# A two-layer graph kernel: second-layer norm with centred W2 and b2, variance from a sum of squares, and a reordered last stage

### Which function is being tuned?

```python
def _L0(h, src, dst, etype, norm, ...):              # N=50000 nodes, D=128, R=32 relations
    W_rel = einsum('rb,bdf->rdf', w_comp, weight)     # 8 bases
    agg = segment_sum(h[src] * norm, etype * N + dst) # 25000 edges are given
    return relu(einsum('rnd,rdf->nf', agg, W_rel) + h_bias + h @ loop_weight)

def _L1(x, (i, j), edge_attr, We, be, W1, b1, W2, b2, eps, gamma, beta):
    agg = segment_sum(x[j] + (edge_attr @ We + be), i)
    h = (1 + eps) * x + agg
    out = relu(h @ W1 + b1) @ W2 + b2
    mu, var = mean(out, -1), var(out, -1)             # the inner norm
    return (out - mu) * rsqrt(var + 1e-5) * gamma + beta

x = layernorm(x + _L0(x, ...))                        # layernorm without gamma and beta
x = layernorm(x + _L1(x, ...))                        # the outer norm
```

### What does the change do?

W2 and b2 have the mean of each of their rows over the output features subtracted, once, on VectorE ahead of the loops. The inner mean of a group's output is then zero, and its variance is the mean of the squares: ScalarE makes that with Square, a scale of 1/sqrt(128) and an accumulated output, which goes where bn_aggr put the variance; the squares themselves go to a tile that nothing reads. VectorE then multiplies the output in PSUM by the reciprocal root and by gamma in one instruction per tile, and `z` is gone. GpSimd's addition of beta additionally waits for VectorE's last instruction of the round before (`norm3`). The gathers are issued two rounds later, the sum of the edge messages, their store and the loads of windows and nodes one round later, and W1, W2 and the inner norm one round later; the orders of the work on SyncE, VectorE and ScalarE within a round change, and the waits for the stores of stage 2 move to the first load of rows on SyncE and are gone on ScalarE.

```diff

```

More of the change, by code:

```diff
@@ L119, in gnn_two_layers @@
         b2_rest = sb("b2_rest", [P, D])
+        w2_mean = sb("w2_mean", [P, 1])
+        b2_mean = sb("b2_mean", [P, 1])
         b2_part = sb("b2_part", [P, 3, D], bf16)
@@ L221, in gnn_two_layers @@
         act_t = sb("act_t", [P, 2, GP])
-        z = srcs[:, 0:2, :].bitcast(f32).rearrange("p s (t d) -> p s t d", t=T)
+        squares = srcs[:, 0, :].bitcast(f32).rearrange("p (t d) -> p t d", t=T)
         ea_t = sb("ea_t", [ED + 1, 2, 2 * P])
@@ L364, in gnn_two_layers @@
         xb3 = sem("xb3")
-        st3a = sem("st3a")
         mv3 = sem("mv3")
@@ L369, in gnn_two_layers @@
         norm3 = sem("norm3")
-        z3 = sem("z3")
+        squared3 = sem("squared3")
         scaled3 = sem("scaled3")
@@ L584, in _ @@
             for s in range(2):
-                sp.wait_ge(rows_stored[s], stored2(s))
                 sp.wait_ge(edges_scattered[s], 64 * len(range(s, EG, 2)))
@@ L592, in stage3 @@
             def stage3(k, u):
+                pk, pu, p, ok = node_group(k, u, 6 + LEAD)
+                if ok:
+                    if isinstance(p, int) and p == 0:
+                        for s in range(2):
+                            sp.wait_ge(rows_stored[s], stored2(s))
+                        for first in range(LEAD):
+                            sp.wait_ge(m2_stored[first], 16)
+                    ck, cu, c, ok = node_group(k, u, 6)
+                    if ok:
+                        sp.wait_ge(m2_stored[cu], 16 * (ck + 1))
+                        sp.sem_inc(wait_passed, 1)
+                    need(sp, sum3, p - U + 1)
+                    load_windows(1, p, mwin[:, pu, :, :], sum_rows, windows_loaded[pu])
+                    need(sp, xb3, p - U + 1)
+                    sp.sem_inc(wait_passed, 1)
+                    load_nodes(sp, pk, pu, x1_rows, nodes_loaded[pu])
+                ck, cu, c, ok = node_group(k, u, 5)
+                if ok:
+                    sp.wait_ge(m2_summed, c + 1)
+                    sp.sem_inc(wait_passed, 1)
+                    sp.dma_start(pairs_of(sum_rows[bass.ds(COMPACT + c * 2 * P, 2 * P), :]), m2[:, cu, :, 0:MC])\
+                        .then_inc(m2_stored[cu], 16)
+                if valid(k, u, NG, U):
+                    c = U * k + u
+                    need(sp, m2_stored[u], 16 * k)
+                    sp.sem_inc(wait_passed, 1)
+                    sp.dma_start(m2[:, u, :, D:M2C], pairs_of(edge_rows[bass.ds(c * 2 * P, 2 * P), :]))\
+                        .then_inc(edges_loaded[u], 16)
                 pk, pu, p, ok = node_group(k, u, 16)
@@ L599, in stage3 @@
                         sp.dma_start(rows, tiles).then_inc(rows_stored[pu % 2], 16)
[L600 to L625, removed]
             each(sp, NG, 16, stage3, U)
@@ L788, in stage3 @@
             def stage3(k, u):
-                ck, cu, c, ok = node_group(k, u, 1)
+                ck, cu, c, ok = node_group(k, u, 3)
                 if ok:
@@ L798, in stage3 @@
                             ).then_inc(x1_gathered[cu], 16)
-                pk, pu, p, ok = node_group(k, u, 12)
+                pk, pu, p, ok = node_group(k, u, 13)
                 if ok:
                     need(pool, y3, p - 2)
+                    need(pool, norm3, p)
                     pool.wait_ge(nodes_loaded[pu], rows_count(pk, pu, nodes2(pu)))
@@ L805, in stage3 @@
                         .then_inc(xb3, 1)
-            each(pool, NG, 12, stage3, U)
+            each(pool, NG, 13, stage3, U)
         @block.vector
@@ L846, in _ @@
             dve.wait_ge(consts_loaded, 16 * CONSTS)
+            dve.tensor_reduce(w2_mean[:, :], w2_sb[:, :], AX.X, ALU.add)
+            link(dve.tensor_reduce(b2_mean[:, :], b2_sb[:, :], AX.X, ALU.add))
+            dve.tensor_scalar(w2_mean[:, :], w2_mean[:, :], 1.0 / D, None, ALU.mult)
+            link(dve.tensor_scalar(b2_mean[:, :], b2_mean[:, :], 1.0 / D, None, ALU.mult))
+            dve.tensor_scalar(w2_sb[:, :], w2_sb[:, :], w2_mean[:, 0:1], None, ALU.subtract)
+            link(dve.tensor_scalar(b2_sb[:, :], b2_sb[:, :], b2_mean[:, 0:1], None, ALU.subtract))
             b2_left = b2_sb
@@ L1152, in stage3 @@
             def stage3(k, u):
-                in_k, in_u, inner, inner_ok = node_group(k, u, 12)
+                inner, inner_ok = node_group(k, u, 13)[2:]
                 out_k, out_u, outer, outer_ok = node_group(k, u, 14)
-                m = in_u % 2
-                o = bank[6 + m]
+                m = u % 2
                 if outer_ok:
-                    dve.wait_ge(z3, outer + 1)
+                    dve.wait_ge(rstd3, outer + 1)
                     need(dve, out_done, outer - 1)
[L1161 to L1165, removed]
-                    for j in range(T):
-                        ins = dve.bn_stats(st[:, m, j, :], o[:, j * D:(j + 1) * D])
-                    ins.then_inc(st3a, 1)
+                    for j in range(T):
+                        ins = dve.scalar_tensor_tensor(out=y[:, out_u % 2, j, :],
+                                                       in0=bank[6 + out_u % 2][:, j * D:(j + 1) * D],
+                                                       scalar=rstd[:, 1 - m, 1, j:j + 1], in1=gamma_sb[:, :],
+                                                       op0=ALU.mult, op1=ALU.mult)
+                    ins.then_inc(scaled3, 1)
+                ck, cu, c, ok = node_group(k, u, 4)
+                if ok:
+                    dve.wait_ge(eam3, c + 1)
+                    dve.wait_ge(x1_gathered[cu], 32 * (ck + 1))
+                    dve.tensor_tensor(m2[:, cu, :, 0:D], m2[:, cu, :, 0:D], m2_banks[cu % 2], ALU.add)\
+                        .then_inc(m2_summed, 1)
                 if outer_ok:
@@ L1171, in stage3 @@
                     dve.wait_ge(xb3, outer + 1)
-                    dve.tensor_tensor(y[:, m, :, :], y[:, m, :, :], xb[:, out_u % 3, :, :], ALU.add)\
+                    dve.tensor_tensor(y[:, out_u % 2, :, :], y[:, out_u % 2, :, :], xb[:, out_u % 3, :, :], ALU.add)\
                         .then_inc(y3, 1)
[L1174 to L1178, removed]
+                nk, nu, n, ok = node_group(k, u, 15)
+                if ok:
+                    dve.wait_ge(rows_stored[nu % 2], stored_before(nk, nu, stored2(nu % 2)))
+                    dve.wait_ge(norm3, n + 2)
+                    for j in range(DVE_TILES):
+                        ins = dve.tensor_scalar(res[:, nu % 2, j, :], y[:, nu % 2, j, :], rstd[:, 1 - m, 0, j:j + 1],
+                                                shift[:, 1 - m, 0, j:j + 1], ALU.mult, ALU.add)
+                    ins.then_inc(out_part, 1)
                 if outer_ok:
@@ L1181, in stage3 @@
                     for j in range(T):
-                        ins = dve.bn_stats(st2[:, m, j, :], y[:, m, j, :])
+                        ins = dve.bn_stats(st2[:, m, j, :], y[:, out_u % 2, j, :])
                     ins.then_inc(st3b, 1)
@@ L1187, in stage3 @@
                         ins = dve.bn_aggr(mv[:, m, 0, j, :], st2[:, m, j, :])
-                if inner_ok or outer_ok:
                     ins.then_inc(mv3, 1)
[L1190 to L1205, removed]
+                pk, pu, p, ok = node_group(k, u, 10)
                 if ok:
@@ L1211, in stage3 @@
                     dve.wait_ge(sd3, inner + 1)
-                    need(dve, z3, inner - 1)
-                    need(dve, out_done, outer - 1)
+                    need(dve, out_done, inner - 2)
                     dve.reciprocal(rstd[:, m, :, :], sd[:, m, :, :]).then_inc(rstd3, 1)
                     dve.wait_ge(rstd3, inner + 1)
-                    dve.scalar_tensor_tensor(out=shift[:, m, :, :].unsqueeze(3), in0=mv[:, m, :, :, 0:1],
-                                             scalar=-1.0, in1=rstd[:, m, :, :].unsqueeze(3),
+                    dve.scalar_tensor_tensor(out=shift[:, m, 0, :].unsqueeze(2), in0=mv[:, m, 0, :, 0:1],
+                                             scalar=-1.0, in1=rstd[:, m, 0, :].unsqueeze(2),
                                              op0=ALU.mult, op1=ALU.mult).then_inc(norm3, 1)
@@ L1397, in stage3 @@
             def stage3(k, u):
-                pk, pu, p, ok = node_group(k, u, 12)
+                pk, pu, p, ok = node_group(k, u, 13)
                 if ok:
                     s = pu % 2
-                    need(pe, z3, p - 1)
+                    need(pe, scaled3, p - 1)
                     pe.wait_ge(act3, p + 1)
@@ L1409, in stage3 @@
                     ins.then_inc(o3, 1)
-                pk, pu, p, ok = node_group(k, u, 11)
+                pk, pu, p, ok = node_group(k, u, 12)
                 if ok:
@@ L1417, in stage3 @@
                         .then_inc(mid3, 1)
-                pk, pu, p, ok = node_group(k, u, 10)
+                pk, pu, p, ok = node_group(k, u, 11)
                 if ok:
@@ L1452, in stage3 @@
                     ins.then_inc(ea3, 1)
-            each(pe, NG, 12, stage3, U)
+            each(pe, NG, 13, stage3, U)
         @block.scalar
```

(33 more changed lines are left out.)

### Where does the old version spend its time?

The page is one execution under the profiler, slowest core; times in us unless marked ns, Lnnn a source line. Parts: engine busy times, 40 slices in busy tenths (PEclk is TensorE's granted clock), DMA queues, the critical chain, the costliest instruction groups (busy, mean ns, idle before and its releaser), DMA issues.

```text
span 1781.5 us, 39282 instructions
## 1 busy us (share of the span) xinstructions
PE 1496.3 (84%) x8088; PEld 1006.0 (56%) x8088; DVE 1407.9 (79%) x5507; ACT 835.5 (47%) x2258; POOL 952.9 (53%) x1257
## 2 busy tenths in 40 slices
PE   0389999999999999968898898488888888888885
PEld 0345555555555555536666666376666666666663
DVE  0657666667766667758999999279999999999998
ACT  0023223223332223326666667156666666666667
POOL 4026556565655556627776776455555555555541
PEclk9978889888888888879999999599999999999998
DMA  5123222223322223229999998566666666666663
GB/s 94 27 57 79 60 59 59 58 62 68 66 59 60 59 59 69 50 65 240 256 265 257 259 261 225 121 168 174 173 173 172 171 172 172 171 172 173 173 168 88
DMA packets 436307, 236.54 MB, mean 133 GB/s; under 512 B 59726, under 2 KB 422255, under 8 KB 436208
## 3 DMA queue, kind: packets, MB, share of 16 engines
q1 hardware_dynamic: 314224, 155.07, 35.9%
q10 hardware_dynamic: 103168, 51.21, 10.0%
q0 software_dynamic: 18816, 29.33, 6.8%
HBM read 154.03 MB, written 81.46 MB: 132 GB/s over the span
## 4 chain that ended last, share of the span: by engine, by line
PE 38%; DVE 28%; issue 18%; ACT 5%; DMA 4%; ACTq 4%; SPq 2%; DVEq 1%; POOL 0%; POOLq 0%
PE bank L1273 23%; DVE st L1167 5%; DVE st L1182 4%; PE bank L1321 4%; DVE marks L1090 4%; PE bank L1300 2%; ACT act_t L1528 2%; DVE mv L1178 2%; DVE xg L1203 2%; DVE mv L1187 2%; DMA x_rows<-marks 2%; ACT marks L1499 2%; PE bank L1305 2%; ACTq L451 2%; DMA edge_out<-in_edge_attr 2%
## 5 line engine op out<-in xcount | busy, mean ns | idle before, releaser
L1273 PE MATMUL bank<-basis_sb,xg_t 128*128 128x512 f32 x784 | 444.7, 719 | 11.7 <-DVE msgs L928 11.7
L794 POOL DMA_INDIRECT xg<-x_rows,xg x196 | 200.0, 1020 | 292.5 <-DMA xg<-edge_rows 257.8
L1468 ACT ACTIVATE seeds<-bank,coef 128x128 f32<-128x128 f32 x588 | 167.5, 366 | 380.8 <-PE bank L1273 366.5
L928 DVE SCALAR_TENSOR_TENSOR msgs<-bank,coef,msgs 128x128 f32<-128x128 f32 x784 | 216.4, 343 | 84.0 <-PE bank L1273 84.0
L1273 PEld LDWEIGHTS bank<-basis_sb,xg_t 128*128 128x128 f32 x784 | 164.8, 221 | 194.0 <-issue 160.3
L705 POOL TENSOR_TENSOR seed_sum<-seeds 128x128 f32<-128x128 f32 x196 | 116.8, 599 | 273.5 <-ACT seeds L1468 243.4
L774 POOL DMA_INDIRECT edge_rows<-edge_now,place_now x196 | 202.0, 1031 | 90.9 <-issue 44.2
L1426 PE MATMUL bank<-self_diag,marks 128*128 128x128 f32 x784 | 162.7, 290 | 89.5 <-DVE marks L1090 89.4
L1560 ACT ACTIVATE srcs<-bank,shift,rstd 128x128 f32<-128x128 f32 x392 | 147.7, 457 | 191.6 <-DVE shift L1216 191.6
L690 POOL DMA_INDIRECT xg<-in_x,src_now x196 | 188.1, 960 | 86.5 <-issue 45.4
L1426 PEld LDWEIGHTS bank<-self_diag,marks 128*128 128x128 f32 x784 | 122.3, 195 | 166.0 <-DVE marks L1090 144.8
(11 more groups left out here) (172 smaller groups left out, 2842.6 us busy)
## 6 DMA issues: line engine op xcount, KB each, us to landing
marks<-msg_rows SPq DMA_DIRECT2D x392, 66.0 KB
marks<-sum_rows SPq DMA_DIRECT2D x392, 66.0 KB
marks<-in_x ACTq DMA_DIRECT2D x97, 256.0 KB
x_rows<-marks ACTq DMA_DIRECT2D x97, 256.0 KB
marks<-x_rows SPq DMA_DIRECT2D x97, 256.0 KB
out<-marks SPq DMA_DIRECT2D x97, 256.0 KB
msg_rows<-msgs SPq DMA_DIRECT2D x49, 264.0 KB, 3.2
sum_rows<-xg SPq DMA_DIRECT2D x98, 132.0 KB, 2.8
```

Of the source, the lines that this page charges most:

```text
L794: pool.indirect_dma_start(out=m2[:, cu, j, 0:D], out_offset=None, in_=x1_rows, in_offset=bass.IndirectOffsetOnAxis(ap=m2[:, cu, j, D + EFR ...
L928: dve.scalar_tensor_tensor(out=msgs[:, s, j, 0:D], in0=of[:, (b % 4) * D:(b % 4 + 1) * D], scalar=coef[:, s, j, b:b + 1], in1=seed_sum[:, ...
L1273: pe.matmul((second_half[w] if half else first_half[j])[:, :], xg_t[:, u % 2, j * P:(j + 1) * P], basis_sb[:, 4 * half:4 * half + 4, :], s ...
L1468: ins = act.activation(seeds[:, j, b, :], first_half[j][:, b * D:(b + 1) * D], ACT.Copy, scale=coef[:, u % 2, j, b:b + 1])
```

### What were the times without the change?

| | before |
|---|---|
| time, median of 3 runs | 1784.3 us (1779.25 to 1786.65) |
| the profiled execution's own time, and its span | 1783.37 us, 1781.5 us |
| busy: TensorE, VectorE, ScalarE, GpSimd | 1496.3, 1407.9, 835.5, 952.9 us |
| third stage, 1150 to 1781 us, GpSimd busy | 309.4 us |
| third stage, share of the DMA engines | 0.64 |
| one aggregation of the inner statistics (L1178, four in a group) | 158 ns |
| TensorE idle before L1426, waiting for VectorE's L1090, 1200 to 1700 us | 82.2 us |

### What was predicted before the run?

VectorE was taken to bound the last stage's 6.44 us groups; about 2.1 us less leaves it 4.4, then TensorE bounds at 5.2. Taking 5.6 us, 0.84 x 98 = 82 us less gives 1702 us, range 1665 to 1748.

### Faster or slower?

New time over old: 1.032, so slower.

The changed kernel takes 1841.6 us (median of 4 runs, 1835.58 to 1846.79) against 1784.7 us before (median of 4 runs, 1779.25 to 1786.65): a ratio of 1.032 with a 95% interval of 1.028 to 1.036. It is slower by about 57 us, where 82 us less were forecast, and lies 94 us above the range.

What follows compares the result with a forecast made beforehand.

Steps and rivals of the forecast that it cites:

- VectorE sets the pace before: Last stage before the change: VectorE, 586.6 us busy of 631, sets the pace, 5.99 us of a 6.44 us group.
- What VectorE loses and gains: VectorE, last stage: lost and added instructions and a shorter L1196 together save about 2.1 us, leaving 4.4 us a group.
- The four multiplications from PSUM: VectorE's four added fused multiplications, at the pace of the four statistics: 0.9 to 1.1 us a group.
- The outer norm's tensor_scalar: VectorE's L1196, 1452 ns on average, is held by GpSimd's addition; with that starting earlier, some 1.2 us go.
- ScalarE pays perhaps 0.3 us more for the squares: ScalarE, last stage: four squares with a sum replace four plain passes, perhaps 0.3 us more, about 4.5 us a group.
- strongest way to slower: Each sum costs ScalarE another 457 ns: 6.0 us, with VectorE in the loop 6.5 a group, 1790 us; slower: 0.03.
- Then TensorE is the next bound, 5.2 us: Last stage after VectorE's relief: TensorE bounds a group at 5.2 us, at a granted clock of 0.97.
- 5.6 us a group, 1702 us: Pace taken for the last stage: 0.84 us less for each of 98 groups, 82 us less, so 1702 us.
- The doubt about the clock: TensorE, nearly always busy, was granted 0.84 in the first stage; at 0.84 its last-stage work would take 6.0 us.

### Why was the prediction wrong?

The main cause of the slowdown is an order of work on SyncE, which issues the last stage's loads and stores, and the prediction did not price it. In the changed kernel SyncE loads a round's windows, which must wait for the edge sums stored in the round before, ahead of storing the next edge sums. A store that the next window load waits for, with that load ahead of the next store, is a ring. The store's issue to the next window load took 3.95 us (the landing of the store 2.9 us of it in the median), the window load to the next store 2.95 us, so no faster compute engine can bring a round under their sum of 6.9 us; 6.97 us a round were measured, where the kernel before had 6.44. Four runs carry this, on a chip where the kernel before took 1788 us. With the store alone put ahead of the loads the changed kernel took 1751 us in place of the 1842 that it took unaltered on the first chip. With the order kept but the loads made to wait for a store two rounds old it took 1755 us. With the output store moved to the front instead, for which ScalarE visibly waited, it took 1856 us. And the window and node loads put ahead of the store of the edge sums in the kernel before, with nothing else changed, slowed it by a factor of 1.016 (1.008 to 1.024).

Step by step:

- "VectorE sets the pace before" (586.6 of 631 us busy) was half right. It was the busiest, but with VectorE relieved to 4.5 us a round and the ring open, a round still took 6.1 us, since SyncE's issues alone fill that. The kernel before was only about 0.35 us a round above SyncE's own limit.
- What VectorE loses and gains was forecast at 2.1 us less, and so 4.4 us a round; it was busy for 4.56 (447.15 / 98). The two agree in part by luck: the 2.1 us were taken off the whole round of 6.44, while off the busy 5.99 they give 3.9. The busy time fell by 1.4 us a round (586.64 less 447.15 over 98), two thirds of the forecast. The four multiplications from PSUM, forecast at 0.9 to 1.1 us, took 1.12 from 1404.08 on. The outer norm's tensor_scalar fell from 1452 to 357 ns (means between 1200 and 1700 us) once GpSimd's addition began with VectorE's round, 1.1 us where 1.2 were forecast. So these terms had the right size, and what makes their sum too large was not separated; VectorE's instructions overlap a little (the next one after this began at 1401.63), which such a sum counts twice. Before, the instruction had started at 1399.74 and ended at 1401.71, beside an addition that ran from 1400.35 to 1401.62; in 75 of 78 rounds it ended 0.08 to 0.11 us after that addition. The Trainium skill's page "SBUF — State Buffer", section "Who interferes with whom", says that a tensor_scalar in a mode with two ports and a GpSimd instruction exclude each other for a whole instruction. The trace agrees in that the two do not overlap in the changed kernel and the instruction takes a quarter of the time. That it was held before although it began 0.61 us ahead of the addition is left open; a gather of GpSimd ran from 1399.38 to 1400.33.
- "ScalarE pays perhaps 0.3 us more for the squares" had the wrong sign, without effect. A square of 261 ns and a read of the accumulator of 195 ns follow each other every 0.25 us; the four ended 1.11 us after the first began, where the four scaled passes before took 1.5. ScalarE fell from 4.19 to 3.80 us a round. The forecast's strongest way to slower, a sum that costs ScalarE another 457 ns per square, did not happen; the kernel became slower by a way that the forecast did not name.
- "Then TensorE is the next bound, 5.2 us" is the step that failed. The sum ranked the compute engines by busy time, and SyncE was not in it. SyncE's round has eight issues: four windows in 1.92 us, nodes 0.39, edges 0.6, the output 0.42 and the edge sums 0.63, with gaps of about 0.3 us between them and some 0.8 us ahead of the windows. That is 6.0 us with hardly a wait (1.1 us of waits in 500 with the ring open), above TensorE's 5.2, and 6.9 with the landing in the ring.
- "5.6 us a group, 1702 us" was a value chosen between TensorE's 5.2 us at a clock of 0.97 and its 6.0 at 0.84. With the ring open and the load of the nodes issued by ScalarE in place of SyncE the kernel took 1697 us, 5.5 us a round (400 us for 73 of GpSimd's additions). That shows what the compute engines allow, but it is a kernel with two more edits, and its nearness to 1702 does not make the forecast right.
- The doubt about the clock (0.84 where TensorE is nearly always busy) did not come true there. At 92% busy the granted clock was 0.97. It was the slowed kernel that had 0.90 over its stage, with TensorE waiting for ScalarE 66 times for 103.4 us in 500 (1.6 us each, 3.8 at most). That was a consequence, since the ring is on SyncE: opening it gave 0.97 back, and closing it in the kernel before took the clock from 0.99 to 0.92 between 1200 and 1700 us (the trace of a run of 1834 us).

Of the 57 us lost, then: without SyncE's ring the change wins 37 us (1788.3 to 1751.2), and the ring costs about 90 (1841.6 less 1751.2). The two leave 53, as they come from two chips.

How the trace before could have told it: its SyncE timeline has a round of 6.08 us from window load to window load (1404.16 to 1410.24), of which 3.96 are issues, with gaps of 0.3 to 0.8 us spread over all of it, and the waits of SyncE's queue are only 20.3 us in 500. And the diff, read for one engine at a time, has a wait on `m2_stored` at lag 6 that now precedes the store at lag 5. A wait for one's own DMA of the round before, standing ahead of the next such DMA, is a ring with the landing in it. The Trainium skill's page "DMA: Bandwidth & Descriptors", section "Rules for kernel authors", advises to issue a DMA early and wait late on its semaphore, so that its fixed cost overlaps; the runs agree, as the same wait one round later gave back all of the loss.

### What carries over to other kernels?

Put the queue that issues DMAs into the sum like any other engine: its issues and gaps a round are a bound, even where no row calls it busy. When a diff reorders such a queue, follow each wait to the DMA that ends it; if that DMA is the queue's own and the next of its kind stands behind the wait, add issue, landing and everything up to the next issue, and compare it with the round. An engine that waits long for a DMA, as ScalarE did here for the output store, need not be held by it: taking that wait away won nothing, twice.

### What did the runs show of the hardware?

- An issue on SyncE took 0.34 us for a 66 KB window with a register as its address (median 345 ns, four in 1.92 us), 0.39 for 256 KB of nodes, 0.42 for 256 KB of output, 0.6 for 36 KB of edges and 0.63 for 132 KB of sums: not ordered by bytes. The gaps between issues were about 0.3 us in the loop, and about 0.1 in the unrolled rounds of the fill (a window load ended at 1145.60 and the next issue began at 1145.70). The Trainium skill's page "DMA: Bandwidth & Descriptors", section "Rules for kernel authors", says that spreading DMAs over SyncE, ScalarE and GpSimd saves only the time of issuing and gives no bandwidth. Here that time was the bound: one load of 256 KB a round moved from SyncE to ScalarE took the kernel from 1751 to 1697 us, over two chips, and the DMA share rose from 0.70 to 0.78.
- The store of 132 KB landed 2.9 us after its issue in the median (2.7 to 3.7), and the loads behind it could start only some 1 us later than that (3.95 us in all). A wait of 0.6 us a round in the profile (41.0 us in 67 waits) stood for 0.9 us a round lost (6.97 against 6.1); the rest of the loss is not in the waits view, and what it is was not tried.
- An accumulated output on ScalarE shows as a second instruction of 195 ns, which overlaps its neighbours; four such pairs were quicker (1.11 us) than four plain passes with a scale and a bias from SBUF (1.50 us).
- GpSimd's addition of 1.27 us held the VectorE instruction beside it, and which one that was depended on the timing. In the kernel before, the outer norm's tensor_scalar began between 0.74 us before the addition and 0.68 us after it in 75 of the 78 rounds between 1200 and 1700 us, and in all 75 it ended 0.08 to 0.11 us after the addition. In the other three it began 1.35 to 2.18 us ahead and took 0.32 to 0.54 us. With the loads put ahead of the store in that kernel, and no other wait added, the tensor_scalar took 342 ns, and the addition of the residual 1478 ns in place of 678.
